# LoRA layer with a residual on eight cores: the first slice of the two operands loaded in blocks of 128 KB, and the first slices multiplied in another order

**Profile.** The page is one execution under the profiler, slowest core; times in us unless marked ns, Lnnn a source line. Parts: engine busy times, 40 slices in busy tenths (PEclk is TensorE's granted clock), DMA queues, the critical chain, the costliest instruction groups (busy, mean ns, idle before and its releaser), DMA issues.

```text
span 180.4 us, 3265 instructions; the slowest of 8 cores (178.7 to 180.4 us)
## 1 busy us (share of the span) xinstructions
PE 169.4 (94%) x1137; PEld 157.6 (87%) x1137; DVE 134.0 (74%) x190; ACT 76.6 (42%) x110; POOL 20.2 (11%) x25
## 2 busy tenths in 40 slices
PE   0199999999999999999999999999999999999994
PEld 0199999999999999999999998888888888889883
DVE  1354945365969999999999894899999699993131
ACT  3444752357324691593805315728070350730000
POOL 1830274000040000002400000000140000000000
PEclk9999999999999999999999999999999999999999
DMA  4989999999999548900402997000040011431113
GB/s 67 267 288 341 341 329 301 299 332 335 349 356 330 219 145 203 385 25 0 116 4 76 265 300 294 0 0 0 2 120 0 0 58 58 182 113 57 58 60 116
DMA packets 8095, 30.63 MB, mean 170 GB/s; under 512 B 1296, under 2 KB 1552, under 8 KB 5776
## 3 DMA queue, kind: packets, MB, share of 16 engines
q1 hardware_dynamic: 7056, 27.29, 46.6%
q0 software_dynamic: 1024, 3.15, 6.0%
HBM read 26.23 MB, written 4.19 MB: 169 GB/s over the span
## 4 chain that ended last, share of the span: by engine, by line
PE 88%; DVE 3%; DMA 3%; issue 2%; ACT 1%; SPq 0%; DVEq 0%; ACTq 0%
PE acc L673 14%; PE acc L685 14%; PE acc L677 13%; PE acc L705 11%; PE acc L707 11%; PE acc L706 11%; PE acc L760 7%; DMA raw_Y<-first_slices 3%; PE acc L700 1%; PE acc L697 1%; PE acc L698 1%; PE acc L723 1%; PE acc L726 1%; PE acc L769 1%; DVE raw_X L523 1%
## 5 line engine op out<-in xcount | busy, mean ns | idle before, releaser
L673 PE MATMUL acc<-w_hi,x_hi 128*128 128x288 f32 (+1 forms) x228 | 66.3, 291 | 0.0
L685 PE MATMUL acc<-w_hi,x_lo 128*128 128x272 f32 (+1 forms) x228 | 64.8, 284 | 0.0
L677 PE MATMUL acc<-w_lo,x_hi 128*128 128x256 f32 x228 | 63.9, 280 | 0.0
L391 ACT ACTIVATE x_hi<-raw_X 128x1024 fp32r<-128x1024 f32 (+1 forms) x30 | 29.9, 1000 | 45.3 <-PE acc L707 25.0
L486 DVE TENSOR_TENSOR x_lo<-raw_X,x_hi 128x1024 fp32r<-128x1024 f32 (+1 forms) x30 | 34.3, 1151 | 15.5 <-ACT x_hi L391 15.4
L673 PEld LDWEIGHTS acc<-w_hi,x_hi 128*128 128x128 f32 x228 | 43.0, 189 | 0.0
L677 PEld LDWEIGHTS acc<-w_lo,x_hi 128*128 128x128 f32 x228 | 42.9, 188 | 0.0
L685 PEld LDWEIGHTS acc<-w_hi,x_lo 128*128 128x128 f32 x228 | 42.9, 188 | 0.0
L491 DVE TENSOR_TENSOR w_lo<-raw_Y,w_hi 128x1024 fp32r<-128x1024 f32 (+1 forms) x30 | 34.4, 1151 | 9.2 <-ACT w_hi L395 9.2
L705 PE MATMUL acc<-w_hi,x_hi 128*128 128x512 f32 x88 | 34.7, 394 | 0.0
L707 PE MATMUL acc<-w_hi,x_lo 128*128 128x512 f32 x88 | 34.5, 392 | 0.0
(11 more groups left out here) (56 smaller groups left out, 124.4 us busy)
## 6 DMA issues: line engine op xcount, KB each, us to landing
raw_X<-xT SPq DMA_DIRECT2D x10, 1024.0 KB, 22.3
raw_Y<-wT SPq DMA_DIRECT2D x8, 1024.0 KB, 17.6
out<-stage SPq DMA_DIRECT2D x15, 256.0 KB, 2.3
raw_X<-first_slices SPq DMA_DIRECT2D x4, 256.0 KB, 6.6
raw_Y<-first_slices SPq DMA_DIRECT2D x4, 256.0 KB, 6.9
raw_X<-second_halves SPq DMA_DIRECT2D x2, 512.0 KB, 11.3
raw_Y<-second_halves SPq DMA_DIRECT2D x2, 512.0 KB, 12.2
out<-stage SPq DMA_DIRECT2D x2, 128.0 KB, 1.7
```

The costliest lines, as they stand in the source:

```text
L391: nc.scalar.activation(x_hi[:, g % 2, k:k + n], what, COPY).then_inc(x_hi_done, 1)
L673: nc.tensor.matmul(acc[:, 2 * r + c, n], x_hi[:, g % 2, k, r * P:(r + 1) * P], w_hi[:, g % 2, k, c, n], start=first, stop=False, skip_grou ...
L677: nc.tensor.matmul(acc[:, 2 * r + c, AC:AC + SUB], x_hi[:, g % 2, k, r * P:(r + 1) * P], w_lo[:, g % 2, k, c * SUB:(c + 1) * SUB], start=F ...
L685: return nc.tensor.matmul(acc[:, 2 * r + c, n], x_lo[:, g % 2, k, r * P:(r + 1) * P], w_hi[:, g % 2, k, c, n], start=False, stop=last, ski ...
```

**Starting point.**

| | before |
|---|---|
| median of three executions | 182.43 us (181.73 to 184.34) |
| the profiled execution: time | 181.92 us |
| the profiled execution: span of the slowest core | 180.4 us |
| spans of the eight cores | 178.7 to 180.4 us |
| TensorE matmul busy | 169.4 us, 94% |
| VectorE busy | 134.0 us, 74% |
| ScalarE busy | 76.6 us, 42% |
| TensorE's granted clock | 9 in all 40 slices (tenths, 9 is the highest digit) |
| in the chain that ended last | PE 88%, DVE 3%, DMA 3% |

**Computes.**

```python
result = jnp.einsum('bsd,od->bso', x, base_weight) + base_bias
A = lora_A_w[adapter_ids]          # rank 16
Bw = lora_B_w[adapter_ids]
h = jnp.einsum('bsd,brd->bsr', x, A)
result = result + jnp.einsum('bsr,bor->bso', h, Bw)
return x + result
```

**Modification.** Slice 0 of X1 and of Y1 is loaded in two blocks of 256 columns (128 KB) each, X1's by SyncE and Y1's by ScalarE, and each block is split by itself. The first eight high-by-high matmuls wait for the blocks they use. All four slices are multiplied with all columns before A is waited for, and A's columns are then done alone for four slices. ScalarE and VectorE split the first half of X for the second group ahead of A, and A for the second group after the first half of Y. GpSimd works out A's row numbers in one instruction, B's in another behind the gathers of A.

```diff
@@ -285,7 +289,9 @@
                 sp.dma_start(out[rows, j * HALF:(j + 1) * HALF], stage[:, o % STAGES]).then_inc(stage_out[o % STAGES], DMA)
 
             sp.dma_start(ids_sb[:], ids).then_inc(ids_in, DMA)
-            for k in range(GC):
+            for c in range(2):
+                sp.dma_start(raw["X1"][:, 0, 0, c * SUB:(c + 1) * SUB], quarters[0, c]).then_inc(x_quarter_in[c], DMA)
+            for k in range(1, GC):
                 load_first(k)
 
...
 
             gp.wait_ge(ids_in, DMA)
 
-            nc.gpsimd.tensor_tensor(rows_sb[:], ids_sb[:, 0], ids_sb[:, 1], ALU.mult).then_inc(rows_ready, 1)
+            nc.gpsimd.tensor_scalar(rows_sb[:, 0:TILES], ids_sb[:, 0, 0:TILES], float(P), ids_sb[:, 2, 0:1],
+                                    ALU.mult, ALU.add).then_inc(rows_ready, 1)
             gp.wait_ge(rows_ready, 1)
-            nc.gpsimd.tensor_tensor(rows_sb[:], rows_sb[:], ids_sb[:, 2], ALU.add).then_inc(rows_ready, 1)
-            gp.wait_ge(rows_ready, 2)
             gather_a(0)
+            nc.gpsimd.tensor_scalar(rows_sb[:, TILES:], ids_sb[:, 0, TILES:], ids_sb[:, 1, TILES:TILES + 1],
+                                    ids_sb[:, 2, TILES:TILES + 1], ALU.mult, ALU.add).then_inc(rows_ready, 1)
             nc.gpsimd.memset(eye_raw[:], 0.0).then_inc(eye_filled, 1)
             gp.wait_ge(eye_filled, 1)
             nc.gpsimd.affine_select(out=eye_raw[:], in_=eye_raw[:], compare_op=ALU.not_equal, fill=1.0, base=0,
@@ -363,6 +370,7 @@
             nc.gpsimd.tensor_copy(eye[:], eye_raw[:]).then_inc(eye_filled, 1)
             for name in ("X1", "Y1"):
                 gp.wait_ge(half_in[name, 1], DMA)
+            gp.wait_ge(rows_ready, 2)
             gather_b(0)
             gather_a(1)
...
 
                     act.wait_ge(unit_done, RT * (g - 1))
                 for x_h in x_halves(g, h):
-                    wait_operand(product, "X", q, x_h)
-                    x_high(g, 2 * x_h, 2)
-                if h == 0 and product in H_PRODUCTS:
+                    if (g, x_h) != (1, 0):
+                        wait_operand(product, "X", q, x_h)
+                        x_high(g, 2 * x_h, 2)
+                if h == 0 and g != 1 and product in H_PRODUCTS:
                     a_high(g)
                 for w_h in w_halves(g, h):
                     wait_operand(product, "Y", q, w_h)
                     w_high(g, 2 * w_h, 2)
+                if h == 0 and g == 1:
+                    a_high(g)
 
             def keep_p1(r):
...
 
                 nc.scalar.activation(b_stack[:], b_raw[:], COPY, scale=mask_sb[:, 0:1]).then_inc(b_hi_done, 1)
 
-            act.wait_ge(warm_cleared, 1)
+            for c in range(2):
+                act.dma_start(raw["Y1"][:, 0, 0, c * SUB:(c + 1) * SUB], quarters[1, c]).then_inc(w_quarter_in[c], DMA)
+            act.wait_ge(probe_cleared, 1)
             nc.scalar.activation(act_probe[:], h_stack[0:1, 0, 0:2].bitcast(f32), COPY)
-            for k in range(GC):
+            for c in range(2):
+                n = slice(c * SUB, (c + 1) * SUB)
+                act.wait_ge(x_quarter_in[c], DMA)
+                nc.scalar.activation(x_hi[:, 0, 0, n], raw["X1"][:, 0, 0, n],
+                                     COPY).then_inc((x_quarter_hi, x_hi_done)[c], 1)
+                act.wait_ge(w_quarter_in[c], DMA)
+                nc.scalar.activation(w_hi[:, 0, 0, c, AC:AC + SUB], raw["Y1"][:, 0, 0, n],
+                                     COPY).then_inc((w_quarter_hi, w_hi_done)[c], 1)
+            for k in range(1, GC):
                 act.wait_ge(first_in["X1", k], DMA)
                 x_high(0, k, 1)
                 act.wait_ge(first_in["Y1", k], DMA)
                 w_high(0, k, 1)
+            act.wait_ge(half_in["X1", 0], DMA)
+            x_high(1, 0, 2)
             a_high(0)
             for n in range(UNITS + 2):
...
                                             ALU.add).then_inc(staged, 1)
 
 
-            nc.vector.memset(h_stack[:, 0:2].bitcast(f32), 0.0).then_inc(warm_cleared, 1)
+            nc.vector.memset(h_stack[0:1, 0, 0:2].bitcast(f32), 0.0).then_inc(probe_cleared, 1)
             nc.vector.memset(h_cols[:].bitcast(f32), 0.0).then_inc(cols_cleared, 1)
 
             dve.wait_ge(cols_cleared, 1)
             for s in range(2):
                 ones = slice(P // 2 + s * AC + RANK, P // 2 + s * AC + RANK + 2)
                 nc.vector.memset(h_cols[:, s, ones].bitcast(f32), 1.0).then_inc(cols_cleared, 1)
-            for k in range(GC):
+            for c in range(2):
+                n = slice(c * SUB, (c + 1) * SUB)
+                dve.wait_ge((x_quarter_hi, x_hi_done)[c], 1)
+                did = nc.vector.tensor_tensor(x_lo[:, 0, 0, n], raw["X1"][:, 0, 0, n], x_hi[:, 0, 0, n], ALU.subtract)
+                if c == 1:
+                    did.then_inc(x_lo_done, 1)
+                dve.wait_ge((w_quarter_hi, w_hi_done)[c], 1)
+                did = nc.vector.tensor_tensor(w_lo[:, 0, 0, n], raw["Y1"][:, 0, 0, n], w_hi[:, 0, 0, c, AC:AC + SUB],
+                                              ALU.subtract)
+                if c == 1:
+                    did.then_inc(w_lo_done, 1)
+            for k in range(1, GC):
                 dve.wait_ge(x_hi_done, k + 1)
                 x_low(0, k, 1)
                 dve.wait_ge(w_hi_done, k + 1)
                 w_low(0, k, 1)
+            split_x(1, 0)
             a_low(0)
             for n in range(UNITS + 2):
...
                 if s + 1 < GROUPS and u < 3:
                     if split_part(s, u) is not None:
                         for h in x_halves(s + 1, split_part(s, u)):
-                            split_x(s + 1, h)
+                            if (s + 1, h) != (1, 0):
+                                split_x(s + 1, h)
                     if ended(n, "P2", "P4") == 0:
 
                         h_split(product_of(n), 0)
                     if (s, u) in DIAG_IN:
                         add_diag(DIAG_IN[s, u])
 
-                    if u == (1 if s == group_of("P2", 1) else 0) and PRODUCTS[(s + 1) // GROUPS_OF] in H_PRODUCTS:
+                    a_unit = 1 if s in (0, group_of("P2", 1)) else 0
+                    if u == a_unit and PRODUCTS[(s + 1) // GROUPS_OF] in H_PRODUCTS:
                         a_low(s + 1)
                     if u != 1:
...
 
             def first_group():
 
-                for k in range(GC):
-                    halves_now = (0, 1) if k < GC - 1 else (1,)
+                for x_part in range(2):
+                    pe.wait_ge((x_quarter_hi, x_hi_done)[x_part], 1)
+                    for c in range(2):
+                        pe.wait_ge((w_quarter_hi, w_hi_done)[c], 1)
+                        for r in range(2 * x_part, 2 * x_part + 2):
+                            plain(r, 0, c, "hh")
+                for part, low in (("lh", x_lo_done), ("hl", w_lo_done)):
+                    pe.wait_ge(low, 1)
+                    for c in range(2):
+                        for r in range(RT):
+                            plain(r, 0, c, part)
+                for k in range(1, GC):
                     for part, high, done in (("hh", x_hi_done, w_hi_done), ("lh", x_lo_done, None),
                                              ("hl", w_lo_done, None)):
                         pe.wait_ge(high, k + 1)
                         if done is not None:
                             pe.wait_ge(done, k + 1)
-                        for side in halves_now:
+                        for side in range(2):
                             for r in range(RT):
                                 plain(r, k, (r // 2 + side) % 2, part)
                 pe.wait_ge(a_lo_done, 2)
                 for r in range(RT):
-                    wide(0, r, GC - 1, r // 2, False, False)
-                    for k in range(GC - 1):
+                    for k in range(GC):
                         did = only_h(r, k)
                     did.then_inc(unit_done, 1)
...
-            "first_slices": laid(np.stack([xT[0, 0, 0], wT[0, 0, 0]]).transpose(2, 0, 1, 3)),
+            "quarters": laid(np.stack([xT[0, 0, 0, :, 0], wT[0, 0, 0, :, 0]])
+                             .reshape(2, P, 2, SUB).transpose(0, 2, 1, 3)),
+            "first_slices": laid(np.stack([xT[0, 0, 0, :, 1:], wT[0, 0, 0, :, 1:]]).transpose(2, 0, 1, 3)),
             "second_halves": laid(np.stack([xT[0, 0, 1], wT[0, 0, 1]]).reshape(2, P, 2, 2, HALF).transpose(2, 0, 1, 3, 4)),
             "a_rows": laid(a.reshape(ADAPTERS, RANK, 2, CHUNKS // 2, P)[:, :, order]
```

More of the change, by code:

```diff
@@ L153, in product_of, with lora_kernel @@
     return PRODUCTS[n // RT // GROUPS_OF]
-def lora_kernel(nc, xT, wT, first_slices, second_halves, a_rows, b_rows, ids, row_mask, out):
+def lora_kernel(nc, xT, wT, quarters, first_slices, second_halves, a_rows, b_rows, ids, row_mask, out):
     f32, f32r, i32 = mybir.dt.float32, mybir.dt.float32r, mybir.dt.int32
@@ L193, in lora_kernel @@
         acc = ctx.enter_context(nc.psum_tensor("acc", [P, 8, BANK], f32))
```

(14 more changed lines are left out.)

**Predicted.** TensorE's start and instruction count were taken to bound the kernel; -2.4 (start) + 0.9 (small matmuls) + 0.3 (wait for A) = -1.2 us from 182.4, or 181.0 allowing for the high run among three before; range 179.6 to 182.3.

**After the run.** New time over old: 1.0102, so slower.

The changed kernel takes 183.9 us against 182.43 before (medians of seven executions each); the ratio is 1.0102, 95% interval 1.0079 to 1.0125. It is about 1% slower, where about 0.8% faster was forecast.

A forecast was written before the change was run, and what follows sets the result against it.

The forecast's parts named there:

- TensorE's start and its count of instructions decide: Whole kernel: once begun, TensorE waits for nothing the chain shows, so these two set the time if later operands keep ahead.
- the slow stretch: Opening: the first 24 matmuls take 4.9 us, about 0.21 us each at 1.2 GHz, and this moves along whole.
- TensorE starts 2.4 us earlier and all of it arrives: Opening: with two 128 KB blocks in by 5.1 us and copies of about 0.7, first matmul near 5.8: -2.4 us.
- Eight more small matmuls, 0.9 us: Matmuls on A: six take 0.68 us, so the eight added cost 0.9 us.
- 0.3 us of waiting for A: At A: its copy stands behind an X copy and is ready near 19.8 us, so about 0.3 us is given back.
- the 19.5 reckoned: TensorE's forecast arrival at A, 5.8 + 12.3 + 1.4 = 19.5 us.
- -2.4 + 0.9 + 0.3 = -1.2: Whole kernel: earlier start, eight more small matmuls and the new wait for A sum to -1.2 us from 182.4.
- the start's term: Opening: the -2.4 us for the first matmul coming near 5.8 us.
- strongest way to a slower kernel: Second X transfer lands 2 us later, A's copy waits, TensorE stalls at A, slow pace lasts longer: 183.0 us.

**Why the prediction was wrong.**

**The main cause: TensorE's clock falls while it multiplies A's columns, or just behind.** The change puts all 32 narrow matmuls of A's columns for h, 32 and 16 columns wide, in a row. On five of the eight cores in the profile the granted clock drops to 0.50 (the lower level, 1.2 GHz) during them or up to 1.2 us behind, and comes back some microseconds later, in the second group. On the slowest core it stood at 0.50 from 24 to 30 us, with TensorE busy all the time. From A's last narrow matmul to a fixed point in P2, the second of the seven products, the three cores whose clock held took 30.1 to 30.2 us, as the kernel before did; four cores with a fall took 31.6 to 31.8, and the slowest 32.2, after losing 1.0 us among the narrow matmuls already. A fall thus costs 1.4 to 3.1 us. Over half of the cores have one, and in eight of the ten executions kept of the changed kernel the slowest of the eight cores did. In the profile the slowest ended at 183.6 us against 180.4 before; with single falls, in the other executions of that comparison, it was 181.4 to 182.0.

The runs bear this out. Counted are cores whose mean granted clock over an execution is under 0.995, in the executions that the ratios use. With the old loads and the new order alone, 10 of 16 cores fell; in the changed kernel 29 of 48, and 19 of 32 when measured again; with all of the change's loads and matmuls, but six matmuls of 256 columns after each eight narrow ones, 1 of 40; in the kernel before 0 of 120, and 1 of 56 on another chip (over all executions, in the same order: 23 of 32, 34 of 56, 19 of 32, 8 of 80, 7 of 168 and 1 of 56; the first two hold twelve cores at 0.81 to 0.87, far below what such a fall gives). That the fall comes from the order is shown. What in the order brings it is not: with four matmuls of 256 columns after each eight narrow ones 18 of 32 fell. Its price in the kernel's time is bounded less well: the changed kernel stands at 1.0102 (1.0079 to 1.0125), the version with six wide ones between at 1.0043 (0.9987 to 1.0100) in another comparison, and over all executions its median was 185.89 us against 183.17 for the kernel before beside it.

The Trainium skill (TensorE: Matmul & The Clock Gate, Part 1: The HAM clock gate) says "the default state is throttled, and activity releases the throttle". The trace agrees: on the slowest core, matmuls of 256 columns follow each other at 0.21 us in the opening and at 0.12 us from 13.2 us on. The Trainium skill (TensorE: Matmul & The Clock Gate, HAM oscillation — how this bites in real kernels) tells of falls across gaps in which TensorE idles. Here the fall came with TensorE busy 2.00 of 2.00 us and no wait.

**TensorE's start and its count of instructions decide: half right, and here a step failed.** TensorE still waits for almost nothing after the opening. But this left out the pace: the prediction priced the small matmuls at their full pace and took the slow stretch to be the opening's alone. The runs show a second slow stretch at 0.50, which costs 1.1 us as a mean of the eight cores.

**TensorE starts 2.4 us earlier and all of it arrives: the term that failed by most.** The first matmul moved by 1.8 us as a mean of the eight cores, from 7.37 to 5.61. What arrives at the other end is less: the last matmul of all columns begins at 20.27 against 19.30, with 12 more of them at 0.118 us (1.42 us), so the gain is 1.42 - 0.97 = 0.45 us. On the slowest core TensorE did two matmuls at 5.11 and then stood until 7.34 for the second 128 KB block, which landed 4.4 us after its issue. And the slow stretch did not move along whole: on that core the full pace was there by 13.5 us, before by 13.2, and as a mean of the cores it came only 0.25 us earlier (11.66 against 11.91). In the version with four wide matmuls between, holding the first matmul until both blocks were split moved it by 1.76 us and the last matmul of all columns by only 0.23.

**Eight more small matmuls, 0.9 us: right.** As a mean, A's last narrow matmul starts 0.38 us later than before; with the 0.45 us gained ahead of it, the eight cost about 0.38 + 0.45 = 0.83 us, in which the slowest core's 1.0 us at the lower clock counts for 0.1.

**0.3 us of waiting for A: did not come.** TensorE reached A at 19.4 to 21.2 us, mostly later than the 19.5 reckoned, and A was ready. With the loads changed and the old order of A kept, the wait is there: 0.8 to 1.5 us on three of eight cores.

**The sum.** In place of -2.4 + 0.9 + 0.3 = -1.2 stand, as means of the eight cores in one execution of each kernel, -0.45 + 0.83 at A's end (+0.38) and about +1.0 more by the point in P2, from the falls: +1.4 us there, +1.6 at the last matmul. Of the 2.8 us between -1.2 and +1.6, the start's term makes up 1.95 and the falls 1.1, less the 0.3 us of waiting that did not come. Even without the falls the change would not have been faster by these traces. The prediction's strongest way to a slower kernel named a stall at A; the loss came without one.

Open: what in the order lowers the clock, and why some cores keep theirs in the same program; why falls remain with the changed loads and the old order (5 of 48, and 14 of 80 over all executions); and a later wait of TensorE for a copy of ScalarE, 0.5 to 1.0 us at the start of P5, the third product, on a core or two of several of these kernels, which wasn't tried.

**What to carry to other kernels.**

Gathering many narrow matmuls in one stretch can cost more than the matmuls themselves, since the clock may fall with TensorE shown busy throughout: look at the granted clock of every core in that stretch, not at busy shares. Leave narrow matmuls between wide ones, and check on all cores that there is enough wide work: four wide after each eight narrow ones was too little here, and with six the falls were rare, though that it wins the time back was not shown. An earlier first matmul is worth only what arrives at the end of the slow opening, so read that end, not the start.

**What the hardware showed that was not expected.**

- A fall of the clock without any idle time: granted 0.50 on five of eight cores, beginning in or up to 1.2 us behind some 3.4 us of matmuls with 32 and 16 columns. It did not come on every core of the same execution.
- In the opening the matmuls follow each other at 0.21 us, 256 columns at 1.2 GHz, while the granted clock in the same rows reads 1.00; there the pace, not the record, shows that stretch.
- Of two blocks of 128 KB issued within a microsecond on the same queue, the second landed about 2 us after the first on the slowest core (the copies behind them begin at 4.24 and 6.47 us), with later transfers already queued.
